# The last sums of a gated time-mix and expert kernel: shared parts made behind another group's products

### Which function is being tuned?

```python
x = L0_attn_x
xn = _layernorm(x)
s = _L0_attn_ref(xn, ...)                     # time mix: three projections, a scan, Wo
# experts: 8, each token has its best 2, with weights topk_w
y = jnp.einsum('tei,eih->teh', _silu(g) * u, w_down)
routed = jnp.einsum('teh,te->th', y, comb)
shared = _silu(h @ sw_gate) * (h @ sw_up) @ sw_down
x = x + s * _silu(routed + shared)
```

### Which lines change?

Shared parts of groups 0 to 3 are made ahead of the loop, before and after. Of the other four, group g + 3 was made behind the products of group g (g = 1 to 4), waiting for the product of group g - 1. Now group g + 2 is made behind the products of group g (g = 2 to 5), waiting for the product of group g - 2. No instruction but these is moved, none is added or removed.

```diff
@@ -1403,9 +1403,9 @@
             for g in range(GROUPS):
                 for t in range(GT):
                     first_part(g, t)
-                if g >= 1 and g + 3 < GROUPS:
-                    pe.wait_ge(gated_set, g)
-                    shared_parts(g + 3)
+                if g >= 2 and g + 2 < GROUPS:
+                    pe.wait_ge(gated_set, g - 1)
+                    shared_parts(g + 2)
```

### What does the profiler show before the change?

The page is one execution under the profiler, slowest core; times in us unless marked ns, Lnnn a source line. Parts: engine busy times, 40 slices in busy tenths (PEclk is TensorE's granted clock), DMA queues, the critical chain, the costliest instruction groups (busy, mean ns, idle before and its releaser), DMA issues.

```text
span 366.1 us, 6403 instructions
## 1 busy us (share of the span) xinstructions
PE 311.1 (85%) x1663; PEld 233.0 (64%) x1663; DVE 275.0 (75%) x725; ACT 207.0 (57%) x503; POOL 183.1 (50%) x194
## 2 busy tenths in 40 slices
PE   5597989867998999999989999999999998666620
PEld 5375656324555556556558999999999986455510
DVE  4877878999889999999964878878787870343490
ACT  3687887837647746736217777777777650121130
POOL 3214172007787787777023666666666662222270
PEclk9589999995999999999999999999999999687995
DMA  7979995002222222222401667776777723994233
GB/s 244 384 306 315 304 284 155 1 0 101 90 79 80 87 89 87 101 101 94 139 0 47 212 184 238 218 244 184 225 231 221 216 91 119 373 387 176 95 111 118
DMA packets 44097, 61.60 MB, mean 168 GB/s; under 512 B 4637, under 2 KB 35232, under 8 KB 43808
## 3 DMA queue, kind: packets, MB, share of 16 engines
q1 hardware_dynamic: 37152, 44.32, 39.6%
q0 software_dynamic: 6480, 16.85, 12.4%
q10 hardware_dynamic: 432, 0.02, 0.1%
HBM read 30.76 MB, written 31.33 MB: 170 GB/s over the span
## 4 chain that ended last, share of the span: by engine, by line
PE 66%; DVE 15%; ACT 6%; issue 5%; DMA 4%; POOL 2%; SPq 0%; ACTq 0%; DVEq 0%; POOLq 0%
PE bank L1214 18%; PE bank L1121 9%; PE bank L1123 9%; PE bank L1122 8%; PE bank L1332 5%; PE bank L1385 3%; ACT rows L494 3%; PE bank L1380 3%; DVE bank L1073 3%; PE bank L1133 2%; PE bank L1351 2%; DMA wx_lo<-expert_rows 2%; PE bank L1228 2%; DVE rows L1082 2%; PE bank L1179 1%
## 5 line engine op out<-in xcount | busy, mean ns | idle before, releaser
L451 POOL DMA_INDIRECT sorted_rows<-rows,place x64 | 68.2, 1065 | 43.5 <-issue 43.5
L463 POOL DMA_INDIRECT expert_rows<-scratch,dest x71 | 70.0, 986 | 37.9 <-issue 19.9
L1214 PE MATMUL bank<-scratch,wa 128*128 128x512 f32 x96 | 46.2, 627 | 2.7 <-DVE scratch L947 1.8
L1121 PE MATMUL bank<-wx_hi,in_hi 128*128 x142 | 46.2, 325 | 0.3 <-DVE in_lo L1043 0.3
L1123 PE MATMUL bank<-wx_hi,in_lo 128*128 x142 | 40.0, 282 | 0.0
L1122 PE MATMUL bank<-wx_lo,in_hi 128*128 x142 | 39.8, 280 | 0.0
L1043 DVE TENSOR_TENSOR in_lo<-bank,in_hi 128x256 fp32r<-128x256 f32 x71 | 29.9, 421 | 13.0 <-ACT in_hi L680 12.4
L706 ACT ACTIVATE bank<-bank 128x1024 f32<-128x1024 f32 (+1 forms) x9 | 8.2, 913 | 45.3 <-DVE bank L1073 45.3
L1214 PEld LDWEIGHTS bank<-scratch,wa 128*128 128x128 f32 x96 | 18.5, 202 | 23.2 <-issue 21.0
L685 ACT ACTIVATE scratch<-bank 128x128 f32<-128x128 f32 x71 | 19.8, 278 | 23.6 <-PE bank L1123 23.6
L1214 PE MATMUL bank<-xring,wa 128*128 128x512 f32 x64 | 29.7, 597 | 3.1 <-ACT scratch L606 2.3
(11 more groups left out here) (197 smaller groups left out, 861.7 us busy)
## 6 DMA issues: line engine op xcount, KB each, us to landing
sorted_rows<-pad_row SPq DMA_DIRECT2D x1, 9159.0 KB, 33.8
xring<-sorted_rows SPq DMA_DIRECT2D x71, 129.0 KB, 2.6
rows<-x SPq DMA_DIRECT2D x8, 512.0 KB, 8.1
wx_lo<-expert_rows SPq DMA_DIRECT2D x4, 1024.0 KB, 11.3
scratch<-expert_w SPq DMA_DIRECT2D x2, 1536.0 KB, 11.7
wx_hi<-expert_rows SPq DMA_DIRECT2D x3, 1024.0 KB, 14.1
scratch<-x SPq DMA_DIRECT2D x5, 512.0 KB
out<-scratch SPq DMA_DIRECT2D x5, 512.0 KB, 2.9
```

The costliest lines, as they stand in the source:

```text
L451: nc.gpsimd.indirect_dma_start(sorted_rows, bass.IndirectOffsetOnAxis(ap=place[:, t:t + 1], axis=0), rows[:, t, :], None).then_inc(scatter ...
L463: nc.gpsimd.indirect_dma_start(expert_rows, bass.IndirectOffsetOnAxis(ap=dest[:, r:r + 1], axis=0), yring[:, r % YRING, :], None, bounds_c ...
L1121: nc.tensor.matmul(out_ap, hi_l, hi_r, start=first_, stop=False)
L1214: mm = nc.tensor.matmul(bank[:, bank_no, :], wa[:, w, k, d * P:(d + 1) * P], mixed[:, k * GROUP:(k + 1) * GROUP], start=k == 0, stop=k == ...
```

### How fast was the old version?

| | us |
|---|---|
| median of three runs | 367.68 |
| the profiled execution's own time | 367.86 |
| its span | 366.1 |
| products of group 1 in the chain of waits, start | 315.84 |
| sum of group 5 in the chain of waits, start | 346.87 |
| end of VectorE's last instruction | 357.71 |

### What did the forecast say?

It took a ring of waits between TensorE and VectorE, not an engine, to bound the last sums. Sum 5 starting at 333.3 instead of 346.84 saves 13.5 us, less 1.0 given back: net 12.5, so 355.2 us, range 353.6 to 358.4.

### Did it help?

Faster: a run takes 3.6% less time than it did.

The kernel after took 353.51 us (median of four runs, 353.19 to 354.89) against 366.96 us for the kernel before beside it: a ratio of 0.9636, 95% interval 0.9591 to 0.9681, so 3.6% faster. The profiled execution took 353.66 us with a span of 351.9 us.

A forecast was written before the change was run, and what follows sets the result against it.

The forecast's parts named there:

- The ring: Last sums: sum 1.66, product 1.14, shared part 1.99 and products 1.74 us run one after another, 6.6 us a group.
- a ring of waits and not an engine bound the stage: Last sums: TensorE's wait for product g - 1 stands behind sum g, which needs products g; 6.6 us a group.
- the lower clock, as was forecast: Last sums before: TensorE's idle 2.8 us lowers its granted clock, so the first two rounds take over 8 us.
- TensorE would not idle any more and keep the clock of 1.00: Last sums after the change: TensorE runs on without idling, at an expected granted clock of 1.00.
- the faster side as forecast: Last sums after: VectorE's work of 2.8 us a group is less than TensorE's 3.73 us.
- TensorE needs 3.73 us a group: Last sums after: a shared part with products takes 3.73 us, three times, to 333.3 us, where sum 5 can start.
- products 1 and 2 take 3.78 and about 2.5 us in a low and rising clock: Start of the stretch: nothing differs until 319.62 us, then products 2 replace shared part 4, about 2.5 us, to 322.1.
- 1.0 us is given back at the sum of group 6: After sum 5, VectorE waits for products 6 until 337.0, 3.7 us later, formerly 2.7: 1.0 us lost again.
- the loads keep up: Group loads: 1 MB at 385 GB/s is 2.7 us, less than 3.73; last group by about 334 us, used at 337.

### Why was the prediction right?

The main cause, measured: one wait, shortened by one group. In the kernel before, TensorE stood ahead of the shared parts of groups 5, 6 and 7 until VectorE had multiplied the sums of the group just before, 8.7 us in three waits, and VectorE took that product up only after a sum that itself needed TensorE's last products. With the change that wait is gone from the trace and the kernel takes 353.51 us instead of 366.96. With the new order of matmuls but the old wait the kernel took 368.88 us. With the old order and the old wait, but VectorE's product placed ahead of its sum, it took 356.82 us (the kernel before beside these two: 367.42). The ring is the cause, and where it is cut matters only for what bounds the stage next.

VectorE's queue shows why the product was late. It was ready to run, but it stood behind a sum that waited for TensorE: in the kernel before the silu of group 2 ended at 326.57 us, and the product of group 2 started at 333.73, right behind the sum of group 3. The Trainium skill, page "PSUM — Partial Sum Buffer", section "Engine vs sequencer instructions", says that the queues of ScalarE, VectorE and GpSimd are strictly first in, first out. By that rule a product must wait for the sum ahead of it; the traces agree, since exchanging the two took TensorE's wait for the product from 8.7 us to 0.3.

Where the time went, in the three traces, from the start of group 1's products to the end of VectorE's last instruction: 41.87 us before (357.71 - 315.84), 37.67 us with the ring kept and its idle time filled with zeros (354.41 - 316.74), 27.13 us after (343.51 - 316.38). So in the profiled executions 4.20 us of the 14.74 are the clock and 10.54 the change of order and waits at a full clock; the medians of the kernel with zeros and of the kernel after, 363.98 and 353.51 us, differ by 10.5 as well. Of the 4.20, 1.0 lies ahead of the first gap that was filled, up to the end of group 2's products (8.02 us before, 7.01 with the zeros): there the clock rose at another moment, which the zeros did not cause. The 10.54 add up from the traces: 8.6 us of VectorE's sum and product, with the handovers, in three rounds (2.87 each); 0.8 us because a shared part behind a gap takes 1.99 us and one behind running matmuls 1.73; 0.1 us in the first products; 1.7 us because shared part 7 no longer stands ahead of the sum of group 5; and 0.75 us given back, as VectorE starts the sum of group 6 3.45 us after that of group 5 (335.36 - 331.91) where it was 2.70 (349.57 - 346.87). The sum of group 5 in the timeline after, and that of group 6 in the timeline before:

```profile
331.91 1.66 DVE L1073 SCALAR_TENSOR_TENSOR bank<-wx_lo,weight,bank 128x256 f32<-128x256 f32 x4 [0.66 <-PE bank L1385]
...
349.57 1.65 DVE L1073 SCALAR_TENSOR_TENSOR bank<-wx_hi,weight,bank 128x256 f32<-128x256 f32 x4
```

The prediction, step by step:

- That a ring of waits and not an engine bound the stage, 6.6 us a round at the full clock: right. With the idle time filled, three rounds took 6.60 us each. The 8.29 and 8.11 us of the first two rounds in the kernel before are then the lower clock, as was forecast.
- That TensorE would not idle any more and keep the clock of 1.00: right. From 320 to 336 us it was busy all of the time at 1.00, and VectorE, the faster side as forecast, waited 0.66 us for it in each round from group 3 on.
- That TensorE needs 3.73 us a group: too long, 3.46 measured. The 1.99 us of a shared part was read behind a gap, where the matmuls start anew; without the gap it is 1.73. This is 0.8 us over three rounds.
- That products 1 and 2 take 3.78 and about 2.5 us in a low and rising clock: they took 5.12 together, 1.1 us less, as the clock rose earlier in this execution (granted clock from 316 to 320 us: 0.59, before 0.50).
- That 1.0 us is given back at the sum of group 6: 0.75 measured.
- That the loads keep up: right, but not for the reason given. TensorE waited for the same single load of 2.6 us as before and for no later one. The forecast set 2.7 us for a group's load against 3.73 us of work and left out its store of 0.5 MB; with it, 1.5 MB at the measured 386 GB/s are an estimated 4.1 us a group, more than TensorE's 3.46. The loads were in time because they are issued ahead: the last one at 321.56 us, landing at about 333.0, for a use at 335.3.

These small terms, 2.2 us in sum, less a start of the stage that was 0.54 us later in the profiled execution, are the 1.7 us by which the forecast of 355.2 exceeded the measured 353.51. The terms were nearly all too long, so they did not cancel. The median of 353.51 us lies 0.1 us below the lower end of the forecast range, 353.6 to 358.4; with the measured ratio, 0.9636, the kernel before at the 367.68 us that the forecast started from would come to 354.3, inside it. How large the clock's part is, the forecast did not say, and the 4.20 us of the profiled executions probably overstate it: the profiled execution of the kernel before had a mean granted clock of 0.938, while 14 of the 24 executions beside the experiments had 0.943 or more. Filling the idle time gained 1.9 us between medians.

### What carries over to other kernels?

When two engines pass work to and fro with gaps on both, write down for each wait what its releaser stands behind in its own queue: a wait for group g - 1 can in truth be one for group g. Adding up the ring's durations gives its period, and moving the wait by one group, or exchanging two instructions on the other engine, takes the period from the sum of both engines' work towards the larger of the two. Here 6.60 us became 3.46 with the wait moved, which is TensorE's work alone, and 3.96 with the two instructions exchanged, which is VectorE's work and a wait for ScalarE. Take the durations for the new schedule from instances that run without a gap ahead of them, and don't read a busy engine as proof that it is the bound: with zeros added TensorE was busy nearly all the time, and the ring still set its period.

### What did the runs show of the hardware?

Gaps of the same length did not cost the clock in the same way. In the kernel before, gaps of 2.88 us had the granted clock at half for parts of two rounds, with shared parts of 2.71 and 3.50 us. With the old wait and the new order three such gaps passed at 1.00, and only the shared part behind the fourth ran at half, 3.78 us. The kernel before varied by several us between executions (365.01 to 369.58), and the faster ones had the higher mean granted clock (0.953 at 365.06 us, 0.938 at 367.70). The Trainium skill, page "TensorE: Matmul & The Clock Gate", Part 1, says that activity releases the throttle and that where the clock changes varies from run to run. The traces agree on both: the two levels met are 1.00 and 0.50, each rise in this stage came while TensorE was busy (in the kernel before at about 321.0, 331.2 and 338.0 us), and the first of these rises came at about 321.0 us in that trace and at 319.2 in the trace of the kernel after.
